# Attention preparation: the projection's copy and its squares move from VectorE to ScalarE

## The diff under test

ScalarE copies both banks of the projection (before: bank 2; VectorE bank 3), waits for its own copies, and squares all 768 columns with one activation. VectorE waits for the squares and begins with their sums.

```diff
         for g in range(NG):
             act.wait_ge(proj_psum, g + 1)
             act.wait_ge(keys_ready, g)
-            nc.scalar.copy(proj[:, 0:2, :].rearrange("p t n -> p (t n)"), bank[2][:, 0:6 * HD]).then_inc(proj_sb, 1)
+            for half in range(2):
+                last = nc.scalar.copy(proj[:, 2 * half:2 * half + 2, :].rearrange("p t n -> p (t n)"), bank[2 + half][:, 0:6 * HD])
+            last.then_inc(proj_sb, 1)
+            act.wait_ge(proj_sb, g + 1)
+            nc.scalar.activation(psq.rearrange("p t n -> p (t n)"), proj.rearrange("p t n -> p (t n)"),
+                                 ACT.Square).then_inc(squares_sb, 1)
             if g + 1 < NG:
                 xt_out(1, g + 1, xnT, proj_psum)
...
         def squares(g):

-            dve.wait_ge(proj_psum, g + 1)
-            own.step(V.tensor_copy(proj[:, 2:4, :].rearrange("p t n -> p (t n)"), bank[3][:, 0:6 * HD]))
-            own.settle()
-            dve.wait_ge(proj_sb, g + 1)
-            own.step(V.tensor_tensor(psq, proj, proj, ALU.mult))
-            own.settle()
+            dve.wait_ge(squares_sb, g + 1)
             own.step(V.tensor_reduce(ssq, psq.rearrange("p t (a n) -> p t a n", a=3), AX.X, ALU.add))
```

More of the change, by code:

```diff
@@ L318, in build @@
         proj_psum, proj_sb, var2_ready, rms_ready = sem("proj_psum"), sem("proj_sb"), sem("var2_ready"), sem("rms_ready")
-        keys_ready, kT_psum = sem("keys_ready"), sem("kT_psum")
+        keys_ready, kT_psum, squares_sb = sem("keys_ready"), sem("kT_psum"), sem("squares_sb")
         k_high, k_low, v_split = sem("keys_high"), sem("keys_low"), sem("values_split")
```

## The computation

```python
x = layernorm(x)
q   = rms_norm(x @ wq_a, q_a_norm_w) @ wq_b            # latent of 64 columns
ckv = x @ wkv_a                                        # 64 latent + 64 rope columns
kv  = rms_norm(ckv[..., :64], kv_a_norm_w) @ wkv_b
k_pe = apply_rope(ckv[..., 64:], cos, sin)
# rms_norm(x, w) = x * rsqrt(mean(x * x, axis=-1) + 1e-6) * w
```

## The kernel as it stood

| | |
|---|---|
| median of 3 runs | 1192.55 us (1191.17 to 1195.83) |
| the profiled execution's own time | 1193.56 us |
| span of its trace | 1191.7 us |
| TensorE busy | 1043.2 us (88%) |
| VectorE busy | 824.7 us (69%) |
| ScalarE busy | 616.5 us (52%) |
| GpSimd busy | 502.7 us (42%) |
| mean granted TensorE clock | 0.957 of full |

### One profiled run, no edit

How to read it: one execution, slowest core, us unless ns; L and a number is a source line. 1 busy time by engine, 2 the same in 40 slices (tenths; PEclk the granted TensorE clock), 3 DMA queues, 4 the chain that set the end, 5 groups by cost and what they waited for, 6 DMA issues and landing times.

```text
span 1191.7 us, 24657 instructions
## 1 busy us (share of the span) xinstructions
PE 1043.2 (88%) x6200; PEld 867.2 (73%) x6201; DVE 824.7 (69%) x1750; ACT 616.5 (52%) x1340; POOL 502.7 (42%) x464
## 2 busy tenths in 40 slices
PE   4579999995646999999999999999989729999995
PEld 4557888784634888888888888888778627887884
DVE  5365556643765999999999999999835455565552
ACT  1243334321125888888888888888810123343321
POOL 2542333333223555555555566655412532333332
PEclk9999999998677999999999999999999859999998
DMA  9844445332100011111010110011464463454231
GB/s 238 248 163 98 99 105 137 61 55 48 36 1 1 10 36 37 35 35 35 35 35 35 35 35 28 27 34 35 142 218 146 129 221 98 106 143 111 44 52 15
DMA packets 71562, 95.41 MB, mean 80 GB/s; under 512 B 9600, under 2 KB 48640, under 8 KB 71296
## 3 DMA queue, kind: packets, MB, share of 16 engines
q1 hardware_dynamic: 57216, 78.04, 21.3%
q0 software_dynamic: 14304, 16.87, 7.8%
HBM read 64.37 MB, written 34.43 MB: 83 GB/s over the span
## 4 chain that ended last, share of the span: by engine, by line
PE 47%; DMA 26%; issue 11%; DVE 4%; POOL 4%; ACT 1%; POOLq 1%; SPq 0%; DVEq 0%; ACTq 0%
DMA out<-shared,small 12%; DMA x_after_moe<-shared,small 12%; PE bank L1535 9%; PE bank L1551 7%; PE bank L1525 6%; PE bank L1552 5%; PE bank L1526 5%; PE bank L1527 5%; PE bank L1514 2%; POOL rows_by_expert L529 2%; PE bank L1515 2%; PE bank L1616 1%; PE bank L1476 1%; PE bank L1352 1%; PE bank L1354 1%
## 5 line engine op out<-in xcount | busy, mean ns | idle before, releaser
L810 ACT ACTIVATE shared<-bank,small 128x512 f32<-128x512 f32 x256 | 175.8, 687 | 57.9 <-DVE small L1184 55.5
L1184 DVE TENSOR_REDUCE small<-bank 128x1 f32<-128x512 f32 x256 | 175.2, 685 | 37.8 <-PE bank L1527 27.6
L1214 DVE TENSOR_TENSOR split_rows_and_inner<-bank,shared_split 128x512 fp32r<-128x512 f32 x256 | 174.7, 682 | 7.0 <-ACT shared_split L819 5.0
L762 ACT CAST split_rows_and_inner<-bank 128x512 fp32r<-128x512 f32 x78 | 45.7, 586 | 246.7 <-PE bank L1337 246.7
L1535 PE MATMUL bank<-constants,shared 128*128 128x128 f32 x1024 | 155.2, 274 | 0.9 <-ACT shared L810 0.9
L1551 PE MATMUL bank<-shared_split 128*128 128x256 f32 x512 | 144.4, 304 | 5.5 <-DVE shared L1208 2.2
L819 ACT CAST shared_split<-bank 128x512 fp32r<-128x512 f32 x256 | 147.3, 575 | 1.0 <-PE bank L1535 1.0
L1354 PE MATMUL bank<-expert_weights_low,split_rows_and_inner 128*128 x312 | 144.1, 462 | 0.0
L1356 PE MATMUL bank<-expert_weights_high,split_rows_and_inner 128*128 x312 | 143.0, 458 | 0.0
L1551 PEld LDWEIGHTS bank<-shared_split 128*128 128x128 f32 x512 | 96.3, 188 | 56.4 <-issue 27.3
L1552 PE MATMUL bank<-split_rows_and_inner,shared_split 128*128 128x256 f32 x512 | 132.8, 282 | 0.0
(11 more groups left out here) (191 smaller groups left out, 2483.8 us busy)
## 6 DMA issues: line engine op xcount, KB each, us to landing
expert_weights<-L_ffn_w_kernel SPq DMA_DIRECT2D x32, 512.0 KB, 4.6
shared<-rows_by_expert SPq DMA_DIRECT2D x78, 129.0 KB, 2.1
expert_weights<-L_ffn_wo_kernel SPq DMA_DIRECT2D x16, 512.0 KB, 6.1
shared<-inverse_sums SPq DMA_DIRECT2D x64, 128.0 KB, 2.9
attended_transposed<-shared SPq DMA_DIRECT2D x32, 256.0 KB, 2.7
expert_weights<-attended_transposed SPq DMA_DIRECT2D x2, 2048.0 KB, 10.2
shared<-attended_transposed SPq DMA_DIRECT2D x2, 2048.0 KB, 10.6
rows_by_expert<-empty_rows SPq DMA_DIRECT2D x23, 129.0 KB, 3.5
```

Source lines behind the costliest of these rows:

```text
L810: nc.scalar.activation(prob[k % 2], bank[k % 4][:, :], ACT.Exp, bias=negmax[:, k % 8:k % 8 + 1], accum_out=psum[par][:, k % 8:k % 8 + 1]). ...
L1184: V.tensor_reduce(negmax[:, k % 8:k % 8 + 1], bank[k % 4][:, :], AX.X, ALU.max, negate=True).then_inc(max_ready, 1)
L1214: V.tensor_tensor(pTl[k // 2 % 2][:, :, at], bank[4 + k % 2][:, :].rearrange("p (c n) -> p c n", c=GT), pTh[k // 2 % 2][:, :, at].bitcast( ...
```

## A guess before measuring

The prediction took the four rounds' chain of waits to run mostly through nearly always busy VectorE. Gains of 1.59 + 1.59 + 0.9 less 0.3 make 3.8 us; 1192.55 - 3.8 = 1188.8 us, range 1186.0 to 1191.8.

## On the chip

Run time stayed within half a per cent, down by 0.24%.

| | before | changed |
|---|---|---|
| median of 22 runs | 1191.74 us (1190.3 to 1196.5) | 1188.87 us (1186.88 to 1194.3) |
| ratio, 95% interval | | 0.9976 (0.9966 to 0.9985) |
| span of the trace | 1191.7 us | 1185.8 us |
| VectorE / ScalarE busy | 824.7 / 616.5 us | 817.5 / 621.2 us |

The kernel is 0.24% faster, 2.9 us (1.8 to 4.1 us by the interval). VectorE's busy time falls by 7.2 us, of which the four copies and multiplies that left it are 6.1 us (0.56 and 0.96 us each). ScalarE's rises by 4.7 us.

A forecast was written before the change was run, and what follows sets the result against it.

The forecast's parts named there:

- The two middle rounds: Second and third rounds of the stage: squares ready on ScalarE before VectorE is free, so all 1.59 us gained in each.
- ScalarE's later half of the transposed rows: In the rounds before attention: ScalarE's half, though delayed, stays ahead of VectorE's half (L915) except for tenths of a us.
- The first round: First round: both engines wait for the projection (306.54); sum starts near 308.4 instead of 308.13, a loss of 0.3 us.
- The square: ScalarE's added square of 768 columns each round: about 0.8 us, estimated from 0.51 us for 384 and 0.58 for 512.
- The fear of table loads: ScalarE's square might pull in table loads of 1.28 us each round, spending the gain; time then near 1194 us.
- The fourth round: Last round: ScalarE starts at 344.65, so the sum starts near 346.5 instead of 347.44, a gain of 0.9 us.
- The gain reaching the end: Last lower keys release the first scores and TensorE bounds the attention behind, so the 3.8 us should reach the end.
- The danger of a clock that stays low for longer: At attention's start: shifted TensorE might stay at half clock some 10 us more, spending the gain; time then near 1194 us.

The follow-up runs named there:

- run 22: The kernel before, with nothing changed, timed 22 times (a count of runs): median 1191.74 us (1190.3 to 1196.5).

## Looking back

### Why the prediction was right, and what it had wrong

**The main cause.** The gain is VectorE's time in a serial stage. Each of four rounds passed through VectorE's stream, where a copy of 0.57 us and a multiply of 0.97 us stood between the previous group's lower keys and the sum of squares, with the handovers 1.58 us. Taking them out made the kernel 2.9 us faster (1191.74 to 1188.87 us, ratio 0.9976, 0.9966 to 0.9985). With two unused multiplies of the same total length put back on VectorE, and ScalarE still doing all copies and squares, the kernel took 1194.21 us beside 1193.20 us of the kernel before, ratio 1.001 (0.9997 to 1.0023): the gain was gone. With four times that work the stage grew by 20.2 us and the kernel took 1216.16 us, ratio 1.0198 (1.0176 to 1.022).

**The two middle rounds, forecast at the full 1.59 us each: right.** ScalarE had gaps there and its squares were done before VectorE was free (313.67 against 316.40 in the second round). The distances between VectorE's sums shrank from 13.76 to 12.19 us and from 13.14 to 11.55 us, by 1.57 and 1.59. In the third round the margin was only 0.60 us (squares ready at 327.35, sum at 327.95), while that group's projection, which stands ahead of ScalarE's copies, took between 4.42 us (here) and 5.46 us in the six kernels traced: before, changed and four variants of it. By an estimate from these rows the slowest would have had the squares ready some 0.4 us after VectorE, so the full gain of this round isn't assured in every execution. The step that ScalarE's later half of the transposed rows stays ahead of VectorE's held as well: it ended at 304.66, 316.06 and 327.83, and VectorE's half began at 305.29, 317.60 and 329.14.

**The first round, forecast as a loss of 0.3 us: right in kind, oversized.** Both engines wait for the projection there. Two copies (0.87 us) and the square (0.85) in a row put the sum 1.76 us behind the projection instead of 1.59, a loss of 0.17 us. The forecast had 1.86 us there; the two copies took 0.87 us back to back, and not twice 0.51.

**The square, estimated at 0.8 us: right.** It took 0.84 us for 768 columns. The Trainium skill, "ScalarE: Activation LUTs", section "What ACT_TABLE_LOAD costs", gives an activation with immediate scale and bias 186 ns plus 0.833 ns for each column; the estimate by that page is 0.83 us, and the trace agrees.

**The fear of table loads: not borne out.** The trace has four table loads before and four after, with none in this stage; the one ahead of the exponentials stands at 359.70 us, 1.28 us long, as it did at 366.68 before. "ScalarE: Activation LUTs" of the Trainium skill, section "Table sets: the hidden batching unit", says that cheap functions such as copy and identity are in every set. The square, too, ran here on the set that was active, with no load of its own.

**The fourth round, forecast as a gain of 0.9 us: this is the step that was off.** From ScalarE's first key cast to the sum it did gain 1.00 us (4.23 to 3.23 us). But the distance from the third sum to that cast grew by 0.61 us (8.18 to 8.79), so that the third and fourth sums came only 0.39 us closer (12.41 to 12.02). 0.48 us of it is TensorE: the last projection took 5.46 us instead of 4.98, at a mean granted clock of 0.51 instead of 0.56, and 0.12 us is VectorE's copy of transposed rows starting later behind the sum (1.19 us instead of 1.07). The forecast kept TensorE's durations as they were when the start moved.

**The gain reaching the end: right for most of it.** The stage is 3.4 us shorter (51.13 to 47.74 us from ScalarE's first copy to the attention's first matmul), against 3.8 forecast. Then the attention's first two matmuls and VectorE's wait for them took 1.26 us instead of 0.77, at a granted clock of 0.50 instead of 0.92, so that the first exponential came 14.05 us after the first matmul instead of 13.56. That leaves 2.9 us there. From its first exponential to its last the attention took another 0.4 us more (493.3 us against 492.9), and behind that the six traces scatter by more than the gain (326.9 to 331.6 us). So that the 2.9 us at the first exponential equals the 2.9 us of the medians is in part chance; the interval of the gain is 1.8 to 4.1 us. The forecast of 1188.8 us met 1188.87 us partly by luck too: the kernel before, run 22 times, is 1191.74 us and not the 1192.55 us that the sum was taken from. The size of the gain was 3.8 forecast and 2.9 measured.

**The danger of a clock that stays low for longer: seen in part.** The forecast took the clock as half when the attention begins, and feared some 10 us more of it, enough to spend the whole gain. In the kernel before, the first two matmuls in fact ran at 0.92 of full, and the half clock began behind them. What showed was 0.5 us in the last projection, 0.5 us in those two matmuls, and 0.4 us between the first exponential and the third (3.37 us instead of 2.96). That the shift caused the second of these is not shown: the stretch from first matmul to first exponential took 14.06 us also in the kernel with VectorE's time put back, which starts its attention 0.4 us from where the kernel before does, and 13.55 us with the copy alone moved.

**Copy and square are worth more together than apart.** With the copy alone moved the stage was 1.8 us shorter, or 1.3 without a projection that ran 0.5 us faster. With the square alone moved it was 0.4 us longer, and its first two distances between sums only 0.11 and 0.13 us shorter: the square then hung on VectorE's own copy, and VectorE, spared a multiply of 0.97 us, waited 0.91 us for ScalarE instead. Only with both moved can the square start as soon as ScalarE has the projection, instead of when VectorE comes to it. The timed ratios of these two (0.9987, 0.9971 to 1.0003, and 0.9986, 0.9972 to 1.0001) don't tell them apart; this reading rests on one trace of each.

### What to carry to other kernels

Work moved to an idle engine was gained here only when its inputs no longer came from the busy engine's own place in the stream: move the whole piece from its first input on, and ask for each round when the results are ready and when the busy engine would ask for them. Rounds where both engines wait for the same producer gain nothing or lose by the slower serial path. Where TensorE's clock is changing, allow for a scatter of half a us to 1 us in each stretch of matmuls, and don't read a gain of that size from a single trace.

### What was not expected of the hardware

- In this sparsely loaded stage the same 16 matmuls of the projection took 2.84 to 5.46 us across groups and kernels, depending on the granted clock they met: 2.84 us at a mean of 1.00, 4.42 at 0.64, 4.98 at 0.56 and 5.46 at 0.51. In the last group alone it was 4.47, 4.76, 4.98 or 5.46 us over the six traces. The times follow no simple order of the start: starting 30.35 us behind ScalarE's first copy it was 4.98 us, at 30.73 it was 4.76, at 29.99 it was 5.46. With one trace of each kernel, the shift and the scatter between executions can't be told apart. The Trainium skill, "TensorE: Matmul & The Clock Gate", section "What's actually happening", says that the gate lets the clock through at either half or full rate; the windows agree: the last projection before ran at 0.50 up to 340.9 us, and the key transposes right behind it, from 341.87, at 1.00, so its mean of 0.56 holds both.
- Unchanged code ahead of the stage reached the same event, ScalarE's first copy of the projection, between 302.45 us and 306.78 us in the six traces of kernels alike up to there. A single pair of spans (1191.7 against 1185.8 us) would have doubled the gain.
